# An earlier first transpose of x1 and first half scores, banks 2 and 4 exchanged, and the product r·u·k moved ahead of the levels

**Trace summary.** How to read it: one execution, slowest core, us unless ns; L and a number is a source line. 1 busy time by engine, 2 the same in 40 slices (tenths; PEclk the granted TensorE clock), 3 DMA queues, 4 the chain that set the end, 5 groups by cost and what they waited for, 6 DMA issues and landing times.

```text
span 62.2 us, 1312 instructions; the slowest of 8 cores (61.6 to 62.2 us)
## 1 busy us (share of the span) xinstructions
PE 57.5 (92%) x390; PEld 48.0 (77%) x390; DVE 45.1 (73%) x175; ACT 36.2 (58%) x111; POOL 27.8 (45%) x57
## 2 busy tenths in 40 slices
PE   3997899998999999999999989999999999999940
PEld 1232698774897679859979929999999999999820
DVE  4347793288999991987964466899999975858960
ACT  4332579998119987567796812694345658574200
POOL 5607400005857878599108650000004999884000
DMA  0796989999999600000000000000000000000002
GB/s 0 190 278 72 243 288 327 297 270 332 311 323 338 232 9 5 0 0 0 5 0 0 0 0 11 0 0 0 0 0 0 0 16 0 0 0 0 0 0 84
DMA packets 2023, 5.64 MB, mean 91 GB/s; under 512 B 224, under 2 KB 736, under 8 KB 2016
## 3 DMA queue, kind: packets, MB, share of 16 engines
q1 hardware_dynamic: 2016, 5.56, 30.2%
HBM read 5.43 MB, written 0.13 MB: 89 GB/s over the span
## 4 chain that ended last, share of the span: by engine, by line
PE 84%; DMA 5%; DVE 3%; issue 1%; ACT 1%; POOL 1%; DVEq 0%; POOLq 0%
PE ps L1170 13%; PE ps L1000 8%; PE ps L1160 6%; PE ps L1159 6%; PE ps L1158 6%; DMA first<-in_first 5%; PE ps L1125 3%; PE ps L1109 3%; PE ps L1095 3%; PE ps L1117 3%; PE ps L962 3%; PE ps L925 2%; PE ps L1006 2%; PE ps L948 2%; PE ps L1082 1%; PE ps L934 1%
## 5 line engine op out<-in xcount | busy, mean ns | idle before, releaser
L371 POOL TENSOR_TENSOR wl<-wffn,wh 128x256 fp32r<-128x256 f32 x16 | 11.3, 744 | 13.7 <-DVE r_tw L850 10.5
L1170 PE MATMUL ps<-wffn,aa 128*128 128x128 f32 x72 | 10.5, 276 | 0.0
L541 ACT ACTIVATE sg<-ps 128x256 f32<-128x256 f32 x16 | 5.9, 384 | 7.6 <-PE ps L1160 7.5
L1158 PE MATMUL ps<-xfh,wh 128*128 128x256 f32 x32 | 10.1, 317 | 0.0
L1170 PEld LDWEIGHTS ps<-wffn,aa 128*128 128x128 f32 x72 | 9.3, 192 | 0.2 <-DVE aa L871 0.2
L1160 PE MATMUL ps<-xfh,wl 128*128 128x256 f32 x32 | 9.1, 285 | 0.0
L1159 PE MATMUL ps<-xfl,wh 128*128 128x256 f32 x32 | 9.0, 283 | 0.0
L871 DVE TENSOR_TENSOR aa<-sg,ps 128x256 f32<-128x256 f32 (+1 forms) x17 | 6.7, 400 | 1.6 <-PE ps L1170 0.7
L925 PE MATMUL ps<-junk 128*128 128x512 bf16 x17 | 6.3, 526 | 1.0 <-DVE junk L575 1.0
L888 DVE SCALAR_TENSOR_TENSOR xtok<-ps,r_tw,xtok 128x128 f32<-128x128 f32 x20 | 6.0, 344 | 0.8 <-PE ps L1170 0.8
L1158 PEld LDWEIGHTS ps<-xfh,wh 128*128 128x128 f32 x32 | 6.1, 192 | 0.0
(11 more groups left out here) (198 smaller groups left out, 125.2 us busy)
## 6 DMA issues: line engine op xcount, KB each, us to landing
wffn<-in_wffn SPq DMA_DIRECT2D x6, 576.0 KB, 11.0
proj<-in_proj SPq DMA_DIRECT2D x1, 384.0 KB, 5.9
post<-in_post SPq DMA_DIRECT2D x1, 352.0 KB, 5.1
gproj<-in_gproj SPq DMA_DIRECT2D x1, 280.0 KB, 4.6
ctxT<-in_ctxT SPq DMA_DIRECT2D x1, 256.0 KB, 5.6
early<-in_early SPq DMA_DIRECT2D x1, 208.0 KB, 3.0
first<-in_first SPq DMA_DIRECT2D x1, 199.5 KB, 3.2
ints<-in_ints SPq DMA_DIRECT2D x1, 168.0 KB, 3.8
```

Source lines behind the costliest of these rows:

```text
L371: g.tensor_tensor(wl[:, e - WHOLE], wffn[:, e, 0:2 * C], wh[:, e - WHOLE].bitcast(F32), ALU.subtract).then_inc(wl_done, 1)
L541: a.activation(sg[:, e % DEPTH, :], gate, ACT.Silu).then_inc(sg_done, 1)
L1158: t.matmul(dst, hi, xfh[:], start=True, stop=False)
L1170: last = t.matmul(y_at(e, h), aa[:, e % DEPTH, tile(h)], wffn[:, e, 2 * C:3 * C], start=e <= E, stop=e != E)
```

**Old kernel.**

| what | value |
|---|---|
| median of three runs | 63.73 us |
| time of the profiled execution | 63.88 us |
| span in the profile, slowest core | 62.2 us (all cores 61.6 to 62.2) |
| TensorE busy | 57.5 us (92%) |
| VectorE busy | 45.1 us (73%) |
| ScalarE busy | 36.2 us (58%) |
| GpSimd busy | 27.8 us (45%) |
| chain that ended last, by engine | PE 84%; DMA 5%; DVE 3%; issue 1%; ACT 1%; POOL 1% |
| granted TensorE clock | 1.0 on every core |

**Reference program.**

```python
x = x + rwkv6_mix(layernorm(x))           # time mixing, heads of 64
x = x + cross_attention(layernorm(x), ctx)  # 256 queries, 512 keys, one softmax over all 128 channels
x = x + moe_ffn(layernorm(x))             # 16 routed experts (top 4 of 2 groups), one shared of width 256

# inside rwkv6_mix, per head
y_t[i] = sum_j r_t[j] * (S[i,j] + u[j]*k_t[j]*v_t[i])
S[i,j] = S[i,j]*exp(w_t[j]) + k_t[j]*v_t[i]

# inside cross_attention
attn = softmax((x @ wq.T) @ (ctx @ wk.T).T * SCALE); attn = where(mask == 0, 0, attn)
out  = (attn @ (ctx @ wv.T)) @ proj_w.T + proj_b
```

**Modification.** In the levels, `ruk` is computed on VectorE directly after `kq`, from `kq` itself; the copy `kq0` on ScalarE and its buffer go, and GpSimd's first scaling of `kq` waits for `ruk` instead of for that copy. In the attention, TensorE's order becomes: transpose of tile 0, second half of the keys, first half scores of tile 0, transpose of tile 1, second half scores of tile 0, the two first value products, both half scores of tile 1. On ScalarE the copy of the first transpose comes directly after the first key copy, one weight copy (`high`) stands behind the second key copy, and one moves from this stretch to the run of them behind the softmax. Banks 2 and 4 are exchanged in the attention, in the two final sums and in the experts.

```diff
-        FIN = (6, 4)
+        FIN = (6, 2)
+        T0 = ((0, 1), (4, 3))
-            return bank[0 if e == DEPTH else (2, 3, 4, 1)[e % DEPTH]]
+            return bank[0 if e == DEPTH else (4, 3, 2, 1)[e % DEPTH]]
-            o = (4, 2)[i] * 512
+            o = (2, 4)[i] * 512
-                return bank[(4, 0)[h]][:, 0:C]
+                return bank[(2, 0)[h]][:, 0:C]
...
                     if j == 0:
-                        pool.wait_ge(kq0_done, 1)
+                        pool.wait_ge(ruk_done, 1)
...
-            act.wait_ge(k_done, 1)
-            a.activation(kq0[:], kq[:], ACT.Copy).then_inc(kq0_done, 1)
...
             key_copy(0)
-            high(11, 13)
             x1T_copy(0)
             key_copy(1)
+            high(11, 12)
             x1T_copy(1)
...
-            high(13, EX)
+            high(12, EX)
...
             v.scalar_tensor_tensor(kq[:], dec[:], 1.0, bank[6][:, 0:S], ALU.min, ALU.mult).then_inc(k_done, 1)
+            dve.wait_ge(k_done, 1)
+            dve.wait_ge(r_done, NH)
+            v.scalar_tensor_tensor(ruk[:], bank[4][:, 0:S], col["u"], kq[:], ALU.mult, ALU.mult).then_inc(ruk_done, 1)
             mix_in(G_)
-
-            def own_products():
-
-                dve.wait_ge(r_done, NH)
-                dve.wait_ge(kq0_done, 1)
-                v.scalar_tensor_tensor(ruk[:], bank[4][:, 0:S], col["u"], kq0[:], ALU.mult, ALU.mult).then_inc(ruk_done, 1)
...
-                if j == 1:
-                    own_products()
-                elif j == 2:
+                if j == 2:
                     add_own(G_)
...
+            def x1_transpose(k):
+                pe.wait_ge(x1_done, k + 1)
+                t.transpose(bank[k][:, 0:P], x1[:, k, :], ident).then_inc(x1T_pe, 1)
+
+            def half_scores(i, h):
+                pe.wait_ge(x1T_done, i + 1)
+                pe.wait_ge(kk_done, h + 1)
+                t.matmul(attended(i)[:, h], x1T[:, tile(i)], KK[:, h * S:(h + 1) * S], start=True, stop=True).then_inc(s_pe, 1)
+
+            x1_transpose(0)
             pe.wait_ge(kk_done, 1)
             keys(1).then_inc(kk_pe, 1)
-            for k in range(NK):
-                pe.wait_ge(x1_done, k + 1)
-                t.transpose(bank[k][:, 0:P], x1[:, k, :], ident).then_inc(x1T_pe, 1)
-                if k == 0:
-                    pe.wait_ge(base_done, 1)
-                    values(range(NK))
-            for i in range(NK):
-                pe.wait_ge(x1T_done, i + 1)
-                for h in range(2):
-                    pe.wait_ge(kk_done, h + 1)
-                    t.matmul(attended(i)[:, h], x1T[:, tile(i)], KK[:, h * S:(h + 1) * S], start=True, stop=True).then_inc(s_pe, 1)
+            half_scores(0, 0)
+            x1_transpose(1)
+            half_scores(0, 1)
+            pe.wait_ge(base_done, 1)
+            values(range(NK))
+            half_scores(1, 0)
+            half_scores(1, 1)
             pe.wait_ge(vv_done, NK)
             values(range(NK, MK))
...
-                    warm(2, 1)
+                    warm(1, 1)
...
-                    last = t.matmul(bank[2 * i + k // 2][:, k % 2 * C:(k % 2 + 1) * C], pr[:, i, tile(k)], pws[:, i, :], start=True, stop=True)
+                    last = t.matmul(bank[T0[i][k // 2]][:, k % 2 * C:(k % 2 + 1) * C], pr[:, i, tile(k)], pws[:, i, :], start=True, stop=True)
```

More of the change, by code:

```diff
@@ L160, in decoder_layer @@
         kq = sb("kq", [C, S])
-        kq0 = sb("kq0", [C, S])
         rp = sb("rp", [C, NK, NH, P])
@@ L229, in decoder_layer @@
         w1_pe, w1_done, w2_pe, dec_done = sem("w1_pe"), sem("w1_done"), sem("w2_pe"), sem("dec_done")
-        k_pe, k_done, kq0_done, r_pe, r_done, ruk_done = sem("k_pe"), sem("k_done"), sem("kq0_done"), sem("r_pe"), sem("r_done"), sem("ruk_done")
+        k_pe, k_done, r_pe, r_done, ruk_done = sem("k_pe"), sem("k_done"), sem("r_pe"), sem("r_done"), sem("ruk_done")
         v_pe, v_done, ds_pe, ds_done = sem("v_pe"), sem("v_done"), sem("ds_pe"), sem("ds_done")
@@ L520, in _ @@
                 act.wait_ge(t0_pe, 2 * i + 1)
-                a.activation(t0[:, i, 0:2, :].rearrange("p k n -> p (k n)"), bank[2 * i][:, 0:S], ACT.Copy).then_inc(t0_act, 1)
-            high(13, EX)
+                a.activation(t0[:, i, 0:2, :].rearrange("p k n -> p (k n)"), bank[T0[i][0]][:, 0:S], ACT.Copy).then_inc(t0_act, 1)
+            high(12, EX)
             for h in range(NK):
@@ L737, in _ @@
                 dve.wait_ge(t0_pe, 2 * i + 2)
-                v.tensor_copy(t0[:, i, 2:4, :].rearrange("p k n -> p (k n)"), bank[2 * i + 1][:, 0:S]).then_inc(t0_dve, 1)
+                v.tensor_copy(t0[:, i, 2:4, :].rearrange("p k n -> p (k n)"), bank[T0[i][1]][:, 0:S]).then_inc(t0_dve, 1)
             final = lambda h: bank[FIN[h]][:, 0:C]
@@ L1075, in _ @@
                     keys(0).then_inc(kk_pe, 1)
-            pe.wait_ge(kk_done, 1)
-            keys(1).then_inc(kk_pe, 1)
             def values(tiles):
@@ L1082, in values @@
                     t.matmul(bank[7][:, tile(k)], ctxT[:, tile(k)], W["wvT"], start=True, stop=True).then_inc(vv_pe, 1)
-            for k in range(NK):
+            def x1_transpose(k):
                 pe.wait_ge(x1_done, k + 1)
                 t.transpose(bank[k][:, 0:P], x1[:, k, :], ident).then_inc(x1T_pe, 1)
-                if k == 0:
-                    pe.wait_ge(base_done, 1)
-                    values(range(NK))
-            for i in range(NK):
+            def half_scores(i, h):
                 pe.wait_ge(x1T_done, i + 1)
-                for h in range(2):
-                    pe.wait_ge(kk_done, h + 1)
-                    t.matmul(attended(i)[:, h], x1T[:, tile(i)], KK[:, h * S:(h + 1) * S], start=True, stop=True).then_inc(s_pe, 1)
+                pe.wait_ge(kk_done, h + 1)
+                t.matmul(attended(i)[:, h], x1T[:, tile(i)], KK[:, h * S:(h + 1) * S], start=True, stop=True).then_inc(s_pe, 1)
+            x1_transpose(0)
+            pe.wait_ge(kk_done, 1)
+            keys(1).then_inc(kk_pe, 1)
+            half_scores(0, 0)
[5 more added lines that the diff above has]
+            half_scores(1, 1)
             pe.wait_ge(vv_done, NK)
```

**Effect.** The edit hardly moved the run time (-0.46%).

| | before | after |
|---|---|---|
| median | 63.81 us (63.66 to 66.65, 10 runs) | 63.48 us (63.31 to 66.50, 10 runs) |
| time of the profiled execution | 63.88 us | 63.45 us |
| span of the slowest core in the profile | 62.2 us | 61.7 us |

The ratio after to before is 0.9954, 95% interval 0.9936 to 0.9972. By 63.81 us that is 0.29 us faster, with an interval of 0.18 to 0.41 us: clear of noise, far from 2%.

What follows compares the result with a forecast made beforehand. The prediction took TensorE's stream of matmuls to bound the kernel. Attention -0.15 us and levels -0.05 us summed to -0.2 us, from 63.73 to about 63.5 us, with a range of 63.05 to 63.85 us.

Steps and rivals of the forecast that it cites:

- What bounds the kernel: Whole kernel: TensorE sets the end, with 84% of the chain of waits; only bringing its stream forward counts.
- The levels' term: Levels: moving the product of 0.47 us ahead of the first scaling of r was put at a net -0.05 us.
- delays level 1 by about 0.23 us: Levels: the 0.47 us product, placed ahead of the first scaling after 0.24 us of idle time, delays level 1 by about 0.23 us.
- the net of -0.05 us: Levels: the delay is paid back two levels later, when the product has left VectorE's queue; net -0.05 us.
- The dropped copy: Levels: the copy removed from ScalarE was said to be off the path; no gain was given for it.
- The attention's term: Attention: an earlier first tile brings the second exponential, and with it the attention's end, forward by about 0.15 us.
- The first exponential was to gain 0.25 us: Attention: offered up to 0.36 us, given 0.25, as value copies ending near 30.25 instead of 30.15 us stand ahead on ScalarE.
- the second exponential gains only about 0.15: Attention: the second exponential, and with it the end of the attention, comes about 0.15 us sooner.
- tile 1's scores end about where they did: Attention: the second tile's scores end about where they did, since TensorE has the same work there.
- The way to the other side: Levels and attention: level 1's delay isn't paid back and value copies hold the exponential; about 63.95 us, no separate chance given.

**Why the prediction was right in its time and wrong in its parts.**

The main cause of the measured outcome is the move of the product r·u·k on VectorE. It stood between the scalings of `rp` for levels 2 and 3, where VectorE had no idle time, and now stands directly behind `kq`, ahead of an idle time of 0.24 us. There it costs the levels about 0.04 us; gone from its old place it gives back 0.28 us. With this half alone the kernel took 63.52 us against 63.72 (ratio 0.9962, 0.9945 to 0.9978), and the stretch of the levels fell from 11.33 to 11.09 us in the median of the eight cores (11.32 to 11.33 before, 11.07 to 11.09 with it); the whole change has 0.9954 (0.9936 to 0.9972). With a filler operation of the same length, 0.47 us, in the product's old place and the product in its new one the gain was gone (1.0001, 0.9984 to 1.0017; 11.37 us).

- **The time.** About 63.5 us was forecast, 63.48 measured; -0.2 us forecast, -0.29 measured, with an interval of -0.18 to -0.41. By stages it is 0.24 - 0.02 = 0.22 us. The sum came out right by luck: both of its terms were off, and one error covered the other.
- **What bounds the kernel.** The forecast said that only what brings TensorE's stream forward counts. It held: from the final sums to the first expert matmul in its split form both kernels take 5.92 us, so what the earlier stages gained was kept.
- **The levels' term: forecast -0.05 us, measured -0.24.** Two steps failed, the size of the delay and the sum. The first was that the product ahead of the first scaling of `rp` "delays level 1 by about 0.23 us". It delayed it by 0.01 us (1.15 us after the first level before, 1.16 after). The scaling did start 0.17 us later, but the record of its first half was 0.13 us shorter where it followed other work (0.34 us against 0.47). It was ready at 1.11 us, and TensorE was busy with a matmul of the token mixing until 1.15. The whole scaling ended 1.43 us after the first level before and 1.46 after. The second was the net of -0.05 us, which doesn't follow from the forecast's own terms: 0.23 us added and 0.47 us leaving later make -0.24. That this is the measured gain is luck as well, as neither term had its size. With the product early and the filler late, the levels took 0.04 us more than before; without the filler they took 0.28 us less than with it. The 0.47 us of the product cost 0.40 us in VectorE's full queue, by the filler's rows, and the scaling for level 3 came 0.35 us sooner (3.01 us after the first level against 3.36), but level 3 itself stood behind other matmuls on TensorE.
- **The dropped copy.** The forecast called the copy `kq0` on ScalarE "off the path". It held: with the copy gone and VectorE's time kept by the filler, nothing was gained. ScalarE idles 2.6 us behind that place before and 2.9 us after.
- **The attention's term: forecast -0.15 us, measured +0.02.** The first exponential was to gain 0.25 us and gained 0.13. The way was as forecast, the value copies stand ahead of it on ScalarE, but their end was mis-sized: it was to come 0.10 us later and came 0.30 us later (4.63 us after the output projection against 4.33). The step that failed is the next, that "the second exponential gains only about 0.15". It gained nothing (5.58 us after the output projection before, 5.59 after). The forecast had said that tile 1's scores end about where they did. They ended at 4.84 us against 4.77, and after the change they rule the second exponential, through tile 1's maxima and bias. Before it VectorE's queue was the limit, but by 0.10 us only (scores ready at 4.77, their maximum started at 4.87), so by an estimate from these rows a faster tile 0 had no more than that to give. With the value copies behind both exponentials on ScalarE the first came another 0.25 us sooner and the second didn't move (5.59 us, attention 8.03 us, ratio 0.9967). With the value products taken from ahead of tile 1's scores as well, tile 1's scores ended at 4.51 us, the second exponential came at 5.26 us, the attention took 7.70 us and the kernel 63.00 us (0.9877, 0.9857 to 0.9898).
- **The rule behind it.** TensorE's matmuls ran in the order of the program in every timeline here, so what stands ahead of the last score is part of its price. The Trainium skill, page "PSUM — Partial Sum Buffer", section "Engine vs sequencer instructions", says the same: the queues of ScalarE, VectorE and GpSimd are strict FIFO, and matmuls start and complete in program order. The traces agree: with the same matmuls ahead of them, tile 1's scores end at 4.77 and 4.84 us, and with the value products behind them at 4.51.
- **The way to the other side.** The forecast's strongest one, 63.95 us, was that TensorE and VectorE hand the delay of level 1 on from level to level. There was hardly a delay to hand on, 0.01 us at level 1 and 0.03 at level 2. A gain is kept, though: level 4 starts 0.24 us sooner after the first level, and so does the stage behind the levels.

**What to carry to other kernels.**

When an operation is moved within an engine's queue, ask at both places whether the engine was idle or saturated, and what the consumer of the delayed work is doing meanwhile. Here an operation of 0.47 us went from a full queue to a place ahead of a gap of 0.24 us. That gave back 0.28 us and cost 0.04, as TensorE was busy with other work until the delayed scaling was ready. When two tiles go through one pipeline, ask how much later the second tile's own input comes: here a faster first tile was worth nothing, as the second tile's scores came no sooner, and what stood ahead of them on TensorE was the thing to move. And add the terms of a forecast with their signs: a sum that comes out right can hide two wrong ones, which only runs of each half alone, or the lengths of single stages, bring to light.

**What was unexpected.**

The lengths of the stages agree within 0.02 us over the eight cores (levels 11.32 to 11.33 before and 11.07 to 11.09 after, attention 8.01 and 8.02 to 8.03), while the moment when the first level starts differs by 0.6 us between the cores of one execution (13.91 to 14.49). So with the start of a stage taken as a mark on each core, one profile of each kernel showed the 0.24 us that the time of the whole showed only with ten runs on each side.

VectorE's operations overlap slightly in the records: the filler starts at 16.37 us and lasts 0.47, and the next operation starts at 16.77, so in the full queue it cost 0.40 us. Of these, 0.28 us reached the end of the levels.
